# A graph network on one core: six result slots in the last node stretch, and one normalisation in four moved to VectorE in the first layer's output stretch

## What was changed

In the first layer's output stretch VectorE normalises the groups 3, 7, 11, ... whole, with a semaphore of its own, `nx_dv`, and ScalarE the other three in four. Whoever waits for a normalised group (the store, the inverse deviation of three groups later, the PSUM bank of four groups later) asks `wait_normalised`. In the last node stretch the results go into six slots, three in work buffer 10 and three in buffer 13; the stores from the second three count on the semaphores `h_in`, which that stretch does not use otherwise. The first layer's node stretch is as before.

```diff
+        def result_rows(l, q):
+            return quad((10, 13)[q % RING // 3], q % 3) if l else quad(10, q % 3)
+        def saved(l, q):
+            return r["h_in"][q % 3] if l and q % RING // 3 else r["nh_out"][q % 3]
+        def wait_free(eng, l, q):
+            k = q % 3
+            if l and q % RING // 3:
+                after(eng, r["h_in"][k], counts_before(2)["h_in"][k] + 16 * (q // RING))
+            elif l:
+                after(eng, r["nh_out"][k], counts_before(1)["nh_out"][k] + 16 * (q // RING))
+            else:
+                after(eng, r["nh_out"][q % 3], counts_before(0)["nh_out"][q % 3] + 16 * (q // 3))
+        def wait_normalised(eng, q):
+            if q % 4 == 3:
+                eng.wait_ge(nx_dv, q // 4 + 1)
+            else:
+                eng.wait_ge(nx_ok, q + 1 - (q + 1) // 4)
...
 # GpSimd, last node stretch
-                    for to, part in run_rows((h1_d, out)[l], q, quad(10, q % 3), False):
-                        pool.dma_start(to, part).then_inc(r["nh_out"][q % 3], 16)
+                    for to, part in run_rows((h1_d, out)[l], q, result_rows(l, q), False):
+                        pool.dma_start(to, part).then_inc(saved(l, q), 16)
...
 # ScalarE, output stretch
-                if q >= 4:
+                if q >= 4 and q % 4 < 3:
                     normalised(q - 4)
...
 # ScalarE, last node stretch (VectorE's normalise_two likewise)
-                    after(act, r["nh_out"][k], was["nh_out"][k] + 16 * (q // 3))
+                    wait_free(act, l, q)
...
-                        last = act.activation(quad(10, k)[0:rows, t, :], ...
+                        last = act.activation(result_rows(l, q)[0:rows, t, :], ...
...
 # VectorE, output stretch
+            def normalised_here(q):
+                k = q % 3
+                dve.wait_ge(nx_n, q + 1)
+                after(dve, r["nh_out"][k], merged_counts["nh_out"][k] + 16 * (q // 3))
+                for t in range(quad_tiles(q)):
+                    rows = tile_rows(4 * q + t)
+                    last = dve.tensor_scalar(quad(8, k)[0:rows, t, :], psum[2 + q % 4][0:rows, t * D:(t + 1) * D],
+                                             norm[0:rows, k, 0, t:t + 1], norm[0:rows, k, 1, t:t + 1], ALU.mult, ALU.add)
+                last.then_inc(nx_dv, 1)
             for q in range(QUADS + 3):
                 if q >= 3:
                     sum_stats(q - 3)
...
                 if 1 <= q <= QUADS:
                     elu_terms(q - 1)
+                if q >= 4 and q % 4 == 3:
+                    normalised_here(q - 4)
```

More of the change, by code:

```diff
@@ L300, in gnn_kernel @@
             sem("pair_sel"), sem("ag_cp"), sem("ag_arg"), sem("ag_exp"), sem("cv_ok"), sem("cv_sq"), sem("cv_mm"))
+        nx_dv = sem("nx_dv")
         zeroed, gn_var, gn_std, gn_ok = sem("zeroed"), sem("gn_var"), sem("gn_std"), sem("gn_ok")
@@ L770, in inverse_row_deviation @@
                 if q >= 3:
-                    pool.wait_ge(nx_ok, q - 2)
+                    wait_normalised(pool, q - 3)
                 pool.tensor_scalar(norm[:, k, 1, 0:n], moments[:, k, 0:n, 0], -1.0, None, ALU.mult)
@@ L777, in save_nx @@
             def save_nx(q):
-                pool.wait_ge(nx_ok, q + 1)
+                wait_normalised(pool, q)
                 for to, part in run_quad(x1_d, q, quad(8, q % 3), False):
@@ L822, in _ @@
                         save_group(q - lag)
-                for k in range(3):
-                    pool.wait_ge(r["nh_out"][k], counts_before(l + 1)["nh_out"][k])
+                if l:
+                    for q in range(QUADS - RING, QUADS):
+                        stores = q // RING + (2 if q == QUADS - 1 else 1)
+                        pool.wait_ge(saved(1, q), (counts_before(2)["h_in"] if q % RING // 3 else counts_before(1)["nh_out"])[q % 3]
+                                     + 16 * stores)
+                else:
+                    for k in range(3):
+                        pool.wait_ge(r["nh_out"][k], counts_before(1)["nh_out"][k])
                 end_stage(pool, 5 + 2 * l)
@@ L1013, in turn_terms @@
                 if q >= 4:
-                    pe.wait_ge(nx_ok, q - 3)
+                    wait_normalised(pe, q - 4)
                 for t in range(quad_tiles(q)):
@@ L1367, in normalise @@
                     act.wait_ge(r["norm_ok"], was["norm_ok"] + q + 1)
-                    after(act, r["nh_out"][k], was["nh_out"][k] + 16 * (q // 3))
+                    wait_free(act, l, q)
                     for t in range(2, quad_tiles(q)):
                         rows = tile_rows(4 * q + t)
-                        last = act.activation(quad(10, k)[0:rows, t, :], quad(12, k)[0:rows, t, :], ACT.Identity,
+                        last = act.activation(result_rows(l, q)[0:rows, t, :], quad(12, k)[0:rows, t, :], ACT.Identity,
                                               bias=norm[0:rows, k, 1, t:t + 1], scale=norm[0:rows, k, 0, t:t + 1])
@@ L1950, in normalise_two @@
                     dve.wait_ge(r["norm_ok"], was["norm_ok"] + q + 1)
-                    after(dve, r["nh_out"][k], was["nh_out"][k] + 16 * (q // 3))
+                    wait_free(dve, l, q)
                     for t in range(2):
-                        last = dve.tensor_scalar(quad(10, k)[:, t, :], quad(12, k)[:, t, :], norm[:, k, 0, t:t + 1],
+                        last = dve.tensor_scalar(result_rows(l, q)[:, t, :], quad(12, k)[:, t, :], norm[:, k, 0, t:t + 1],
                                                  norm[:, k, 1, t:t + 1], ALU.mult, ALU.add)
```

## The program it belongs to

```python
def _layernorm(x, axis=-1, eps=1e-05):
    m = jnp.mean(x, axis=axis, keepdims=True)
    v = jnp.var(x, axis=axis, keepdims=True)
    return (x - m) / jnp.sqrt(v + eps)
...
# end of the attention layer (batch: all zeros, so one mean and variance for all nodes)
y = out_c / jnp.sqrt(var[batch] + GN_EPS) * gn_weight + gn_bias
return jax.nn.elu(y)
...
# end of each relational layer
h = jnp.tanh(agg + h @ loop_w[l] + bias[l])
...
x = _layernorm(x + _L0_gnn_ref(...), axis=-1)   # first-layer output stretch
x = _layernorm(x + _L1_gnn_ref(...), axis=-1)   # last node stretch
```

## Baseline

| what | value |
|---|---|
| device time, median of 3 runs | 3523.31 us (3517.05 to 3526.33) |
| profiled execution, its own time | 3525.09 us |
| span of that execution | 3523.2 us |
| TensorE busy | 3061.5 us (87%) |
| VectorE busy | 2378.3 us (68%) |
| ScalarE busy | 1846.4 us (52%) |
| GpSimd busy | 2158.5 us (61%) |
| mean DMA rate | 164 GB/s |
| busiest of the 40 slices of the page, in the first layer's node stretch | 297 GB/s |

### Its profile

The page is one execution under the profiler, slowest core; times in us unless marked ns, Lnnn a source line. Parts: engine busy times, 40 slices in busy tenths (PEclk is TensorE's granted clock), DMA queues, the critical chain, the costliest instruction groups (busy, mean ns, idle before and its releaser), DMA issues. The chain is left out here.

```text
span 3523.2 us, 65964 instructions
## 1 busy us (share of the span) xinstructions
PE 3061.5 (87%) x17551; PEld 2170.5 (62%) x17551; DVE 2378.3 (68%) x7747; ACT 1846.4 (52%) x4346; POOL 2158.5 (61%) x2605
## 2 busy tenths in 40 slices
PE   4999999999994888788779999969979999967775
PEld 3887777777773555577645555558845555545554
DVE  3665556555554999777767777734447777758887
ACT  2554455444442444599846666524436666635554
POOL 6777777777760222388867777612257777726666
PEclk9999999999996999899989999989989999989998
DMA  4555555555543888588623333369933333359896
GB/s 93 135 139 130 126 135 135 130 132 132 128 121 103 242 247 243 192 269 270 228 78 104 104 103 105 97 216 297 293 120 104 104 104 104 104 156 290 279 284 199
DMA packets 647765, 579.29 MB, mean 164 GB/s; under 512 B 74467, under 2 KB 534628, under 8 KB 647396
## 3 DMA queue, kind: packets, MB, share of 16 engines
q1 hardware_dynamic: 494580, 335.02, 32.5%
q0 software_dynamic: 82688, 207.65, 21.1%
q10 hardware_dynamic: 70128, 32.39, 3.4%
HBM read 366.34 MB, written 208.43 MB: 163 GB/s over the span
## 5 line engine op out<-in xcount | busy, mean ns | idle before, releaser
L1879 DVE SCALAR_TENSOR_TENSOR work<-bank,coef,work 128x128 f32<-128x128 f32 x2400 | 674.9, 344 | 239.9 <-ACT work L1314 235.4
L1045 PE MATMUL bank<-basis_s,work 128*128 128x512 f32 x1600 | 755.8, 595 | 1.5 <-ACT work L1307 1.5
L748 POOL DMA_INDIRECT work<-in_x_dram,slot_src x400 | 390.7, 977 | 130.0 <-issue 129.4
L748 POOL DMA_INDIRECT work<-in_x_dram,slot_dst x400 | 392.2, 980 | 121.9 <-issue 121.9
L797 POOL DMA_INDIRECT work<-x_d,slot_src x400 | 382.1, 955 | 131.8 <-issue 121.6
L797 POOL DMA_INDIRECT work<-h_d,slot_src x400 | 382.0, 955 | 132.0 <-issue 121.6
L1314 ACT ACTIVATE work<-bank,coef 128x128 f32<-128x128 f32 x800 | 293.9, 367 | 226.3 <-PE bank L1045 226.3
L1045 PEld LDWEIGHTS bank<-basis_s,work 128*128 128x128 f32 x1600 | 274.5, 191 | 196.7 <-issue 192.8
L1091 PE MATMUL bank<-work,loop_s 128*128 128x512 f32 x392 | 214.9, 631 | 72.7 <-ACT work L1355 72.7
L762 POOL DMA_DIRECT2D conv_d<-work x99 | 73.8, 750 | 324.8 <-DVE work L1768 315.5
L1056 PEld LDWEIGHTS bank<-work 128*126 128x126 f32 x1600 | 207.7, 189 | 101.6 <-issue 100.9
(11 more groups left out here) (279 smaller groups left out, 7458.3 us busy)
## 6 DMA issues: line engine op xcount, KB each, us to landing
w_d<-work SPq DMA_DIRECT2D x800, 62.5 KB
work<-in_x_dram SPq DMA_DIRECT2D x194, 256.0 KB, 3.1
work<-x_d SPq DMA_DIRECT2D x194, 256.0 KB, 3.9
w_d<-work SPq DMA_DIRECT2D x400, 66.9 KB
work<-w_d SPq DMA_DIRECT2D x398, 64.0 KB, 3.2
work<-w_d ACTq DMA_DIRECT2D x390, 64.0 KB, 3.3
xl_d<-work SPq DMA_DIRECT2D x97, 256.0 KB
work<-xl_d SPq DMA_DIRECT2D x97, 256.0 KB, 3.7
```

Source lines behind the costliest of these rows:

```text
L748: pool.indirect_dma_start(quad(k, i % 3)[:, c, :], None, x, bass.IndirectOffsetOnAxis(ap=table[:, a:a + 1], axis=0)).then_inc(e_in[i % 3], 16)
L1045: pe.matmul(psum[YBANKS[k % 5]][:, :], quad(1, i % 2)[:, c, :], basis_s[:, l, :, :].rearrange("k b n -> k (b n)"), start=True, stop=True). ...
L1879: ins = dve.scalar_tensor_tensor(o, psum[YBANKS[k % 5]][:, b * D:(b + 1) * D], coef[:, i, l, c, b:b + 1], o, ALU.mult, ALU.add)
```

## Measured

The kernel now needs 1.4% less time.

The changed kernel takes 3473.28 us (median of 4 runs, 3469.53 to 3479.93) against 3520.18 us for the kernel before (4 runs, 3514.71 to 3526.33). The ratio is 0.9862, with a 95% interval of 0.9836 to 0.9889: about 47 us faster, where 28 were forecast, and just under the low end of the range (3474). The profiled execution took 3479.93 us with a span of 3478.1 us.

A forecast was written before the change was run, and what follows sets the result against it. ScalarE was taken to bound the output stretch, and store waits, then the DMA, the last node stretch. The sum 3523 - 14 - 15 = 3494 was rounded to 3495 us, range 3474 to 3518.

The forecast's parts named there:

- 14 us for the output stretch: First layer's output stretch: moving a quarter of normalisation to VectorE cuts 2.94 to 2.80 us a group, 0.14 us x 98.
- 15 us for the last node stretch: Last node stretch: six slots remove the store wait; the DMA limit would allow 21 us, counted as 15 us.
- The mechanism: Last node stretch: both normalisers wait for the store three groups back, ScalarE 133.2 us, VectorE 53.0 us; six slots remove it.
- its ceiling: Last node stretch: DMA is next after the slots; 279 to 297 GB/s would save 6% of some 355 us, 21 us.
- VectorE's gaps would hardly count: Last node stretch: with six slots, the gaps of VectorE, at 82.6%, hardly count and the DMA is next.
- ScalarE's 92% busy share: First layer's output stretch: ScalarE, working 92.4 us of a 100 us window, bounds it at 2.94 us a group.
- the ring: First layer's output stretch: the three-slot store ring stays, so 2.80 us a group was taken instead of 2.62 us.
- spread evenly on paper: Output stretch, per group: the moved quarter takes 0.38 us off ScalarE and adds about 0.30 us to VectorE.
- The way to lose that was named: VectorE's in-order wait every fourth output group, 1 us in 24 groups, and DMA full in last stretch: 3535 us; slower 0.08.

## Review

### Why the prediction was wrong

The direction was right and the size was not: about 47 us were gained where 28 were forecast. The sum had two terms, 14 us for the output stretch and 15 us for the last node stretch. Measured, the first is a loss of some us and the second about four times as large.

**The main cause: six result slots in the last node stretch take away the wait for the store, and that alone shortens the stretch by 58 us (352.2 to 294.5 us).** Another trace with three slots gave 346.4 us, and four traces with six slots 294.1 to 294.5 us, so the gain is 52 to 58 us. With the slots alone, and every normalisation of the output stretch on ScalarE as before, the kernel took 3460.98 us, 0.9848 of before (0.9815 to 0.9881), with a last stretch of 294.1 us; with the move of a quarter alone it took 3520.51 us, 1.0015 of before.

The mechanism was named rightly: the normalisers stood waiting for the store of three groups back. The chain of waits of the kernel before shows the round trip (start us, us, what):

```profile
3302.77 4.43 DMA out_dram<-work
...
3307.56 0.34 DVE work L1953
3307.90 0.30 DVE moments L1943 x4
...
3308.90 0.69 DVE work L1929
...
3312.17 1.01 POOL norm L808
3313.26 0.20 POOL norm L810
3313.46 0.27 issue
3313.75 5.60 DMA out_dram<-work
```

From one store issue in the chain to the next one go 10.98 us: the store lands, VectorE normalises into the freed slot (L1953), measures (L1943), takes a residual sum (L1929), GpSimd makes the deviation (L808, L810) and issues a store. GpSimd issues three stores in that time, so three groups pass, 3.66 us a group, close to the 3.74 that the stretch ran at. The same chain in the changed kernel, the 15 longest pieces of the window from 3300 to 3315, has no DMA in it:

```profile
by line: issue 32.9%; DVE work L1972 23.1%; DVE bn L1976 21.4%; DVE work L1996 12.9%; DVE moments L1986 9.9%; DVE work L1734 1.9%; DVE norm_arg L1989 1.2%
...
3303.61 0.55 issue
3304.16 0.69 DVE work L1972
3305.09 0.60 DVE bn L1976 x3
3306.72 0.55 issue
3307.26 0.69 DVE work L1972
```

It runs along VectorE's own instructions, 3.10 us from one residual sum (L1972) to the next.

**The step that failed in this term is its ceiling.** The prediction let the stretch speed up only until the DMA moved 297 GB/s, the busiest slice on the page before, and read a DMA share of 0.89 as nearly full. The changed kernel moves 339 GB/s over the 280 us from 3160, and with one of VectorE's two tiles given to ScalarE 370 to 374 GB/s. The slice with 297 GB/s lies in the first layer's node stretch, and there the kernel before keeps TensorE busy 99% of the time (busy us and instructions of PE, PEld, DVE, ACT and POOL, then the clock, the DMA share and GB/s):

```profile
2400.00:2500.00 100.00, 98.98 (x671) 80.12 (x670) 48.70 (x76) 44.50 (x75) 20.02 (x38) 1.00 0.92 296
```

So 297 GB/s was seen in a stretch full of TensorE work, and 279 GB/s in one that waits for its stores; the DMA then passed both. The DMA share doesn't give the ceiling either: 0.89 at 279 GB/s, scaled to a share of 1, is 313 GB/s, and 0.81 at 265 in the output stretch is 327, while the share rose to 1.06 at 370 GB/s. What remains when the store's wait is gone is VectorE's own work: it was busy 82.55 us for 26.5 groups in the 100 us window before, 3.1 us a group, and the stretch came out at 3.08. The prediction gave VectorE's 82.6% but didn't turn it into 3.1 us a group, and said only that VectorE's gaps would hardly count. (3.74 - 3.1) x 98 is 63 us, near the 58 measured. That VectorE and not the DMA is the limit now was tried: with one tile of four on VectorE instead of two the stretch fell to 270.4 us, 2.84 us a group, and the kernel took 3449.85 us.

The Trainium skill, "DMA: Bandwidth & Descriptors", section "Specifications", states an HBM limit of about 358 GB/s for one core, worked out as half of the 716 GB/s of a stack, a share for two cores. By it, as an estimate, the 1.05 MB of a group (279 GB/s over 3.77 us) would need 2.93 us, and the term could have been up to (3.74 - 2.93) x 98 = 79 us. This program runs on one core, and with one tile of four on VectorE its DMA passed that share: 370 GB/s held over 100 us, so the measurement decides.

**The output stretch: moving a quarter of the normalisation to VectorE cost time instead of gaining 14 us.** In the changed kernel the stretch takes 306.8 us; with the same slots in the last stretch but no quarter on VectorE it takes 296.3 us. Three traces with the quarter gave 302.8 to 306.8 us and two without it 296.3 and 299.7 us, so the loss is 3 to 10.5 us. Two steps failed.

First, ScalarE's 92% busy share was read as the bound. Part of the pace was again the round trip through three slots: with six slots there too and ScalarE doing every group, ScalarE became 100% busy, a group fell from 2.92 to 2.68 us, and the stretch to 277.8 us. The prediction saw the 18.8 us of waits for the store and took the ring as a reason to round its gain down, not as a cause of the pace.

Second, the quarter was spread evenly on paper, 0.30 us more for VectorE and 0.38 us less for ScalarE in each group. In the kernel it is one whole group in four, and four tiles took 1.36 us of VectorE's time, where 1.20 were counted. This is VectorE in the kernel with six slots in both stretches and the quarter (start us, busy us, instruction):

```profile
1607.61 0.69 DVE L1868 SCALAR_TENSOR_TENSOR work<-work 128x512 f32<-128x512 f32 x1
1608.22 0.88 DVE L1874 BATCH_NORM_STATS2 bn<-bank 128x6 f32<-128x128 f32 x4
1609.51 0.45 DVE L1861 TENSOR_SCALAR work<-work 128x512 f32<-128x512 f32 x1 [0.41 <-ACT work L1312]
...
1610.35 0.69 DVE L1868 SCALAR_TENSOR_TENSOR work<-work 128x512 f32<-128x512 f32 x1
1610.96 1.36 DVE L1895 TENSOR_SCALAR work<-bank,norm 128x128 f32<-128x128 f32 x4
1612.24 0.88 DVE L1874 BATCH_NORM_STATS2 bn<-bank 128x6 f32<-128x128 f32 x4
...
1613.86 0.69 DVE L1868 SCALAR_TENSOR_TENSOR work<-work 128x512 f32<-128x512 f32 x1
...
1616.08 0.69 DVE L1868 SCALAR_TENSOR_TENSOR work<-work 128x512 f32<-128x512 f32 x1
```

and ScalarE in the same 8 us:

```profile
1608.68 0.79 ACT L1312 ACTIVATE work<-bank,gn_cols 128x512 f32<-128x512 f32 x1
1609.35 0.74 ACT L1318 ACTIVATE work<-work,ones 128x512 f32<-128x512 f32 x1
1610.88 0.78 ACT L1312 ACTIVATE work<-bank,gn_cols 128x512 f32<-128x512 f32 x1 [0.79 <-PE bank L1046]
...
1612.45 1.51 ACT L1326 ACTIVATE work<-bank,norm 128x128 f32<-128x128 f32 x4 [0.19 <-POOL norm L808]
...
1616.02 1.50 ACT L1326 ACTIVATE work<-bank,norm 128x128 f32<-128x128 f32 x4 [0.79 <-POOL norm L808]
```

From one ELU sum (L1868) to the next VectorE takes 2.74 us, then 3.51 us in the turn with the 1.36 us of normalising, then 2.22 us. In the group that ScalarE is spared it has no more to do and waits 0.79 us for TensorE; in the groups in which it normalises, VectorE waits for it (0.41 us at 1609.51) and it waits for the deviation (0.79 us at 1616.02). The engines hand every group to one another in order. The short turn of 2.22 us makes up a part of the long one, but not all of it. No engine is full (VectorE 90%, ScalarE 85%), and a group takes 2.84 us, against 2.68 with ScalarE alone. With six slots in both stretches the quarter cost 12.5 us of the stretch, 290.3 against 277.8 us (3452.85 against 3436.58 us of the whole time).

That it is the lump, and not the amount of work, is read from these turns and from the idle shares; it wasn't isolated by a run of its own. VectorE taking one tile of every group could have it read the PSUM bank that ScalarE reads at the same time, and this wasn't tried. The Trainium skill, "PSUM — Partial Sum Buffer", section "PSUM bank collisions raise a hardware error", counts a read by ScalarE together with a read by VectorE, in one bank and the same 32 partitions, among the pairs that raise the error; no run here shows it.

**The way to lose that was named** was an in-order wait of VectorE in every fourth group, 1 us in 24 groups, and 3535 us in all (3523 + 10 is 3533, rounded up). VectorE's waits there are small (0.4 us for the store in 200 us); by the turns above it is the 1.36 us of work itself that delays the others. The stretch lost 3 to 10.5 us, less than the 24 us of this sum and not by the wait that it named. The time still fell, since the DMA in the last stretch, which this way to lose took as full, wasn't.

### What to carry to other kernels

When a store's landing stands in the chain of waits, the gain of more slots is the stretch's pace minus the work a group of the busiest engine behind it, taken from the same window; cap it by the DMA only if that rate was reached in a stretch in which no engine was full and nothing else was waited for. Look for the same round trip (slots, store latency, one engine's order) in the neighbouring stretches before calling a 92% busy engine their bound. Work moved in whole groups to another engine should be priced by the turn that gets it as well as by the mean: here the mean load of every engine stayed below the pace, and the stretch still lost 12.5 us. That the lump is the reason is read from the turns and not isolated.

### What the runs showed of the hardware

The DMA moved 370 to 374 GB/s over 100 us windows with a share of 1.06, loads and stores of 64 and 256 KB mixed; a share near 0.9 at 280 GB/s was no sign of a limit. The page of the kernel before shows no slice above 297 GB/s. From issue to landing a 256 KB store of the last stretch took 3.8 us (median) while the DMA moved 286 GB/s, 4.4 us at 339 and 4.9 us at 372. VectorE's 128x128 scale and shift took 402 ns each from PSUM (21.8 us for 64, which follow each other so closely that four take 1.36 us) and 340 ns from SBUF. In the first layer's node stretch, at 296 GB/s, TensorE was busy 99% of the time; that this is what holds it there wasn't tried.
